# Fewer weight copies ahead of the encoder's outputs, unbroken fillers, a bias split in halves and an epsilon column in a vision tower on eight cores

## The chip, the cores and the metric

The kernel runs on all 8 cores of one Trainium2 chip, one image to a core, with the same program on each. Each core has TensorE (PE), VectorE (DVE), ScalarE (ACT), GpSimd (POOL) and SyncE (SP), which issues every transfer. Each engine takes its own instructions in the order written; semaphores order the engines against each other. The metric is the device time of the slowest core, in microseconds (us).

## What is computed

One image of 3 x 128 x 128 becomes 64 patch tokens of 192 numbers, with two class tokens ahead of them: 66 rows. They pass an encoder with complex-valued attention and then a tower of four layers. Layers 1 and 3 of the tower add a mixture of eight experts, two of which count for each row.

```python
h = tok(x)                                   # 64 patches @ W + b + positions, 2 class rows
h = h + attn(layernorm(h))                   # encoder: softmax(|complex scores|), 12 heads of 16
h1 = layernorm(h)                            # centred, times 1/sqrt(var + 1e-5)
for i in range(4):                           # the tower, D = 192, 12 heads of 64, F = 768
    nx = rms(x, ln1[i]); x += softmax(nx@Wq @ (nx@Wk).T + bias) @ (nx@Wv) @ Wo
    nx = rms(x, ln2[i]); y = relu(nx@wi) @ wo
    if i in (1, 3):
        y += sum(cw[e] * (gelu(nx@w1[e]) @ w2[e]) for e in range(8))   # cw: two largest gates
    x += y
out = h + rms(x, ln_f)                       # rms: w * x / sqrt(mean(x*x) + 1e-6)
```

## The kernel before

All 66 rows lie on partitions, so each product is one row of tiles; the work is a chain of small stages. Every projection weight is a matrix of 128 x 1152 numbers of four bytes, one of the 52 entries of `SPLITS`; the text calls the m-th of them matrix m. In layer 0 they are 0 and 1 (query and key, in halves), 2 (value), 3 and 4 (dense block), in layer 1 5 to 7 (query, key, value), 8 onward (dense block and experts).

For precision a weight enters TensorE as a high and a low part. SP loads it into one of eight `raw` slots, of which the seventh and eighth are the tiles `tokw` and `wc_sb`, free once the embedding and the encoder's products are done. ScalarE copies it to the high part (`high_parts`, `hi_ready`); then VectorE or POOL subtracts that from the raw weight (`low_parts`, line 281). `LOW_BY_POOL` says which of the two makes a matrix's low part, and `POOL_LOWS`, `DVE_LOWS` and `HIGHS` up to which matrix each engine goes at each place of a layer. SP reloads the slot of matrix m with matrix m + 8 when the low part of m is done (line 324).

The order around the change, engine by engine:

- TensorE: fillers (`warmth`, products of a zero tile that nobody reads), the relative-position bias for all distances, the patch embedding, the transposes of the centred rows, the encoder's products, scores, transposed probabilities and context; then for each layer the bias into the scores' banks (`bias_in`), `x_transposes`, the query and key projections (`rows_main`, `rows_rest`), attention, output projection, and the blocks.
- ScalarE: `x_main(0)`, copies of matrices 0 and 1, `q_tok`, the other copies of the encoder, matrix 2, the squares of the scores, their roots, the exponentials, the copies of the transposed probabilities; then matrices 3 to 6, and only then `x_main(1)`, which makes the first 128 rows of `xT_hi` for layer 0.
- VectorE: bias columns out of PSUM (line 911), embedding sums, centring, `k_tok`, low parts of 0 and 1, magnitudes, maxima and their subtraction from `prob` (lines 997 and 999), low part of 2, the sums of the exponentials and their inverses (928, 929), the normalised context (1008), residual (1009), centring (914 to 917); then `x_tail(1)`, the scaling of `h` (1018), `q_tok` (1022).
- POOL: constants, the zero tile of the fillers, roots (`inverse_root`, lines 349 and 350: an add of epsilon, then a power), the bias split into high and low part (375, 377) and its share of the low parts. In layer 0 it makes those of matrices 3 to 5, waits for `diag_ready` (attention's inverse sums), makes 6 and 7, and then the root for the second norm; behind that 8 and 9.
- SP: inputs, weights 0 to 2, then it waits for the bias columns, stores them to DRAM, waits for the store and loads them back skewed (lines 333 to 335), and goes on with the weights.

The main lines that set the order of ScalarE and of the bias:

```python
            split_at = high_parts(0, 2)          # ahead of q_tok
            split_at = high_parts(split_at, 3)   # ahead of the squares
            split_at = high_parts(split_at, 7)   # ahead of x_main(1)
            pool.wait_ge(pT_ready, 2)
            nc.gpsimd.tensor_tensor(bias_split[:, 1], bias[:, :], bias_split[:, 0].bitcast(F32), ALU.subtract).then_inc(bias_ready, 1)
```

## Time and profile before

| | |
|---|---|
| median of 3 runs | 194.28 us (193.44 to 194.43) |
| the profiled execution's own time | 192.59 us |
| its span, the slowest core (0) | 191.0 us |
| spans of the other cores | 186.5 to 190.9 us |
| busy on core 0: PE, DVE, ACT, POOL | 174.4, 107.5, 116.3, 121.4 us |

The profile is of one execution. Its page and the timelines are those of core 0, the slowest, unless another is named. Busy times overlap, and a share of busy time is a mean over stages with different limits. A line of the timeline gives a start and a duration; in square brackets stands how long the engine idled before and what released it. The granted clock of TensorE has two levels in these rows, 1.00 (2.4 GHz) and 0.50 (1.2 GHz).

### The profile page before, as it was taken

The numbers are of one execution on the slowest core, as the hardware profiler recorded it, in microseconds if no ns is written. First come the engines' busy times: TensorE is split into PE (matmuls) and PEld (weight loads), VectorE is DVE, ScalarE is ACT, GpSimd is POOL, SyncE is SP. The second block draws the span as 40 slices with busy tenths as digits, with TensorE's granted clock in tenths as the row PEclk, the third lists the DMA queues.
The fourth block names the chain that finished last, engine by engine and source line by source line (L and its number), as shares of the span: only waits on it lengthen the run. The fifth ranks groups of instructions, "written<-read, shape, count | busy, mean of one in ns | idle before, by whom it ended". The sixth has DMA issues, their size and how long they took to land.

```text
span 191.0 us, 4662 instructions; the slowest of 8 cores (186.5 to 191.0 us)
## 1 busy us (share of the span) xinstructions
PE 174.4 (91%) x1489; PEld 120.9 (63%) x1489; DVE 107.5 (56%) x256; ACT 116.3 (61%) x190; POOL 121.4 (64%) x84
## 2 busy tenths in 40 slices
PE   5895997799989989999999999898999999999990
PEld 1532563476656766677788967665576668778890
DVE  0134973236333273889999723632327389999562
ACT  3017975456767666599765746676567469993200
POOL 5010135950899955079999949599895408999601
PEclk9999696589999999999999999999999999999999
DMA  4993999993176574308999997635846330820000
GB/s 102 247 293 111 202 299 329 320 362 140 20 225 179 197 219 145 137 5 236 282 291 331 338 353 254 219 109 196 233 153 237 127 125 10 258 106 3 0 3 11
DMA packets 9979, 35.36 MB, mean 185 GB/s; under 512 B 1973, under 2 KB 2595, under 8 KB 9957
## 3 DMA queue, kind: packets, MB, share of 16 engines
q1 hardware_dynamic: 9957, 35.07, 59.0%
q8 instruction: 13, 0.21, 0.4%
q14 instruction: 9, 0.07, 0.1%
HBM read 35.01 MB, written 0.06 MB: 184 GB/s over the span
## 4 chain that ended last, share of the span: by engine, by line
PE 65%; DMA 12%; issue 5%; POOL 5%; SPq 4%; DVE 3%; ACT 3%; POOLq 0%; ACTq 0%; DVEq 0%
PE big L410 46%; PE sc L410 10%; PE tp L473 7%; DMA tokw<-weights 7%; DMA bias_rows<-bias_cols 5%; POOL split L281 4%; SPq L329 2%; ACT v_tok L747 1%; DVE rc L928 1%; DVE inv_diag L1030 1%; SPq L307 1%; ACT hid L858 1%; POOL rstd L350 1%; PE tp L468 0%; PE tp L410 0%
## 5 line engine op out<-in xcount | busy, mean ns | idle before, releaser
L281 POOL TENSOR_TENSOR split<-raw,split 128x1152 fp32r<-128x1152 f32 x27 | 81.2, 3032 | 10.2 <-DVE cw L947 6.0
L744 ACT ACTIVATE split<-raw 128x1152 fp32r<-128x1152 f32 x40 | 45.1, 1162 | 5.4 <-DMA raw<-weights 5.4
L410 PE MATMUL big<-split,xT_hi 128*66 128x384 f32 (+1 forms) x192 | 36.6, 364 | 2.7 <-ACT xT_hi L747 2.7
L281 DVE TENSOR_TENSOR split<-raw,split 128x1152 fp32r<-128x1152 f32 x13 | 26.2, 2024 | 2.2 <-POOL rstd L350 1.0
L410 PEld LDWEIGHTS big<-split,xT_hi 128*66 128x66 f32 (+1 forms) x192 | 16.6, 140 | 16.9 <-issue 14.2
L410 PE MATMUL big<-split,hidT_hi 128*66 128x192 f32 x240 | 25.4, 255 | 0.8 <-ACT hidT_hi L744 0.8
L410 PEld LDWEIGHTS big<-split,hidT_hi 128*66 128x66 f32 x240 | 21.7, 137 | 5.0 <-issue 4.8
L281 POOL TENSOR_TENSOR split<-wc_sb,split 128x1152 fp32r<-128x1152 f32 x6 | 18.2, 3032 | 8.1 <-DVE cw L947 6.1
L410 PE MATMUL big<-split,xT_lo 128*66 128x384 f32 (+1 forms) x96 | 21.3, 347 | 0.0
L410 PE MATMUL big<-warm 128*128 128x512 bf16 x56 | 18.5, 461 | 1.7 <-POOL warm L352 1.7
L858 ACT ACTIVATE hid<-big,rstd 66x384 f32<-66x384 f32 x20 | 10.7, 577 | 11.1 <-PE big L410 8.7
L410 PE MATMUL big<-split,hidT_lo 128*66 128x192 f32 x120 | 14.0, 252 | 0.0
L1064 DVE CAST hidT_hi<-tp 128x198 fp32r<-128x198 f32 x36 | 11.3, 355 | 4.3 <-PE tp L473 3.9
L924 DVE TENSOR_TENSOR hidT_lo<-tp,hidT_hi 128x198 fp32r<-128x198 f32 x40 | 12.5, 353 | 2.0 <-ACT hidT_hi L744 2.0
L1022 DVE TENSOR_SCALAR q_tok<-big,rstd 66x384 f32<-66x384 f32 x8 | 4.9, 613 | 15.1 <-PE big L410 15.1
L281 POOL TENSOR_TENSOR split<-tokw,split 128x1152 fp32r<-128x1152 f32 x3 | 8.0, 2651 | 7.5 <-DVE inv_diag L1030 7.5
L473 PE MATMUL tp<-ident,hid 66*128 66x66 f32 x120 | 11.3, 228 | 0.8 <-ACT hid L858 0.8
L349 POOL TENSOR_SCALAR rstd<-ms 66x1 f32<-66x1 f32 x9 | 1.9, 215 | 15.6 <-ACT sq L778 15.3
L410 PEld LDWEIGHTS big<-split,hidT_lo 128*66 128x66 f32 x120 | 11.7, 137 | 0.0
L410 PE MATMUL sc<-split,xT_hi 128*66 128x384 f32 (+1 forms) x64 | 11.7, 352 | 0.0
L473 PEld LDWEIGHTS tp<-ident,hid 66*128 66x128 f32 x120 | 9.6, 142 | 3.1 <-issue 2.9
L410 PEld LDWEIGHTS big<-split,xT_lo 128*66 128x66 f32 (+1 forms) x96 | 9.6, 140 | 2.6
(157 smaller groups left out, 272.4 us busy)
## 6 DMA issues: line engine op xcount, KB each, us to landing
raw<-weights SPq DMA_DIRECT2D x40, 576.0 KB, 5.8
tokw<-weights SPq DMA_DIRECT2D x6, 576.0 KB, 4.3
wc_sb<-weights SPq DMA_DIRECT2D x6, 576.0 KB, 4.9
o_raw<-weights SPq DMA_DIRECT2D x4, 576.0 KB, 9.0
wc_sb<-wcomplex SPq DMA_DIRECT2D x1, 768.0 KB, 7.0
tokw<-tok_w SPq DMA_DIRECT2D x3, 192.0 KB, 4.5
bias<-bias_rows SPq DMA_DIRECT2D x1, 204.2 KB
patch_sb<-patches SPq DMA_DIRECT2D x1, 198.0 KB, 2.7
```

Of the source, the lines that this page charges most:

```text
L281: engine.tensor_tensor(w[:, 1, :], raw[m % RAW_SLOTS][:, 0:SLOT], w[:, 0, :].bitcast(F32), ALU.subtract).then_inc(lo_ready[parity], 1)
L307: sp.dma_start(tokw_sb[:, ks, :], tok_w[:, ks, :]).then_inc(in_tok[part], 16)
L329: sp.dma_start(raw[m % RAW_SLOTS][:, 0:SLOT], weights[at]).then_inc(w_loaded[m % RAW_SLOTS], 16)
L350: return nc.gpsimd.tensor_tensor(dst, dst, exponent[:, :], ALU.pow)
L410: return nc.tensor.matmul(out_ap, lhsT, rhs, start=first, stop=last, **kw)
L473: last = nc.tensor.transpose(bank_ap[:, n * S:(n + 1) * S], src[:, j * 128:(j + 1) * 128], ident[0:S, 0:S])
L744: return nc.scalar.activation(dst, src, ACT.Copy)
L747: return nc.scalar.activation(dst, src, ACT.Identity, scale=scalar)
L858: nc.scalar.activation(hid[n % 2][:, b * HALF:(b + 1) * HALF], hid_banks(e)[b][0:S, 0:HALF], ACT.Gelu if e else ACT.Relu, scale=rstd[:, k: ...
L924: return nc.vector.tensor_tensor(dst, whole, hi.bitcast(F32), ALU.subtract)
L1022: nc.vector.tensor_scalar(tok["q"][:, half * HALF:(half + 1) * HALF], big[2 * half][0:S, 0:HALF], rstd[:, k:k + 1], None, ALU.mult).then_i ...
L1064: nc.vector.tensor_copy(hi[:, part_of[part], :], tiles(tp[part])).then_inc(hTd_ready, 1)
```

## The change

- ScalarE copies one matrix ahead of `q_tok` instead of two, matrix 1 ahead of the squares, matrix 2 between the exponentials and the copies of the transposed probabilities, and 3 to 5 ahead of `x_main(1)`. All its later copies shift by one matrix.
- VectorE makes one low part ahead of the magnitudes and two behind the subtraction. Low parts of matrices 6 and 9 go from POOL to VectorE: 6 in layer 0 ahead of the wait for the second norm's root, 9 in layer 1 ahead of the wait for the first norm's root.
- POOL only copies the high part of the bias, behind the last subtraction; VectorE makes the low part in halves, one between the two inverse sums and one ahead of layer 0's `q_tok`, and `bias_in` waits for its own half. POOL waits for both ahead of its low parts.
- The scaling of `h` by the norm goes from VectorE to ScalarE.
- At the start VectorE clears the fillers' tile, twelve fillers run in one piece ahead of the embedding, the bias product follows the embedding, and ScalarE copies its columns out. The encoder has more fillers, layer 0 has 11 and 2 instead of 4 and 1 ahead of its transposes, the later layers have fewer.
- For the last norm a column beside the rows holds the root of D times epsilon, so that the sum of squares contains it and POOL's add falls away.

```diff
-LOW_BY_POOL = {m for m in range(len(SPLITS)) if 3 <= m < 14 or 27 < m < 40 or m % 2 and m > 14}
-POOL_LOWS = ((6, 8, 10), (13, 14, 14), (32, 34, 36), (39, 40, 40))
-DVE_LOWS = (3, 15, 28, 41)
-HIGHS = ((8, 9, 11, 12, 14), (15, 16, 18, 18), (32, 33, 35, 36, 38), (39, 40, 42, 42))
+LOW_BY_POOL = {m for m in range(len(SPLITS)) if 3 <= m < 14 and m not in (6, 9) or 27 < m < 40 or m % 2 and m > 14}
+POOL_LOWS = ((5, 6, 9), (13, 14, 14), (32, 34, 36), (39, 40, 40))
+DVE_LOWS = ((0, 7), (10, 15), (0, 28), (0, 41))
+HIGHS = ((7, 8, 10, 11, 13), (14, 15, 17, 18), (32, 33, 35, 36, 37), (38, 39, 41, 42))
...
             pool.wait_ge(bias_loaded, 16)
-            done(nc.gpsimd.tensor_copy(bias_split[:, 0], bias[:, :]))
-            pool.wait_ge(pT_ready, 2)
-            nc.gpsimd.tensor_tensor(bias_split[:, 1], bias[:, :], bias_split[:, 0].bitcast(F32), ALU.subtract).then_inc(bias_ready, 1)
+            pool.wait_ge(sub_ready, 2)
+            nc.gpsimd.tensor_copy(bias_split[:, 0], bias[:, :]).then_inc(bias_hi_ready, 1)
...
+            pool.wait_ge(bias_ready, 2)
             split_at = 0
...
+            pool.wait_ge(xt_full, 2 * k)
+            nc.gpsimd.memset(h_pad[:, D:D + 1], float(D * EPS_RMS) ** 0.5).then_inc(eps_ready, 1)
             pool.wait_ge(ms_ready, k - 1)
-            inverse_root(rstd[:, k:k + 1], ms[:, k:k + 1], EPS_RMS).then_inc(rstd_ready, 1)
+            nc.gpsimd.tensor_tensor(rstd[:, k:k + 1], ms[:, k:k + 1], exponent[:, :], ALU.pow).then_inc(rstd_ready, 1)
...
             pe.wait_ge(warm_ready, 1)
-            warmth(6, big[0])
-            pe.wait_ge(in_bias, 16)
-            mm(tp[1][0:H, 0:BIAS_COLS], rel_sb[:, :], oneh_sb[:, :], True, True).then_inc(bias_full, 1)
-            warmth(2, big[0])
+            warmth(12, big[0])
...
             last.then_inc(emb_full, 1)
+            pe.wait_ge(in_bias, 16)
+            mm(tp[1][0:H, 0:BIAS_COLS], rel_sb[:, :], oneh_sb[:, :], True, True).then_inc(bias_full, 1)
             warmth(6, big[0])
...
                 bias_in(0)
                 if layer == 0:
-                    warmth(4, big[0])
+                    warmth(11, big[0])
                     pe.wait_ge(cvar_ready, 2)
-                    warmth(1, big[0])
+                    warmth(2, big[0])
                 else:
-                    warmth(4 if layer - 1 in MOE_LAYERS else 2, big[0])
+                    warmth(2, big[0])
                 x_transposes(k, h_pad)
-                warmth(2, big[0])
+                warmth(1 if layer else 2, big[0])
...
+            act.wait_ge(bias_full, 1)
+            copy(bias_cols[:, :], tp[1][0:H, 0:BIAS_COLS]).then_inc(bias_cols_ready, 1)
             x_main(0)
-            split_at = high_parts(0, 2)
+            split_at = high_parts(0, 1)
...
-            split_at = high_parts(split_at, 3)
+            split_at = high_parts(split_at, 2)
...
                 nc.scalar.activation(prob[:, g], prob[:, g], ACT.Exp).then_inc(exp_ready, 1)
+            split_at = high_parts(split_at, 3)
             for g in range(2):
                 transposed_probs(0, g)
-            split_at = high_parts(split_at, 7)
+            split_at = high_parts(split_at, 6)
...
+                else:
+                    act.wait_ge(rstd_ready, 2)
+                    act.wait_ge(xt_full, 4)
+                    scaled(h[:, :], h[:, :], rstd_ln[:, 1:2]).then_inc(h_scaled, 1)
...
-            mean_square(NORMS - 1)
+            act.wait_ge(eps_ready, 1)
+            act.wait_ge(*residual_done(NORMS - 1))
+            nc.scalar.activation(sq_eps[:, :], h_pad[:, 0:D + 1], ACT.Square, scale=float(D) ** -0.5,
+                                 accum_out=ms[:, NORMS - 1:NORMS]).then_inc(ms_ready, 1)
...
+            def bias_low(half):
+                dve.wait_ge(bias_hi_ready, 1)
+                nc.vector.tensor_tensor(bias_split[:, 1, half], bias[:, half], bias_split[:, 0, half].bitcast(F32), ALU.subtract).then_inc(bias_ready, 1)
...
-            split_at = low_parts(nc.vector, dve, 0, 0, 2)
+            split_at = low_parts(nc.vector, dve, 0, 0, 1)
...
-            for g in range(2):
-                done(inverse_sums(g, g + 1))
+            done(inverse_sums(0, 1))
+            bias_low(0)
+            done(inverse_sums(1, 2))
...
                 x_tail(k)
+                if layer:
+                    split_at = low_parts(nc.vector, dve, 0, split_at, DVE_LOWS[layer][0])
+                dve.wait_ge(rstd_ready, k + 2)
                 if layer == 0:
-                    dve.wait_ge(rstd_ready, 2)
-                    done(nc.vector.tensor_scalar(h[:, :], h[:, :], rstd_ln[:, 1:2], None, ALU.mult))
-                dve.wait_ge(rstd_ready, k + 2)
+                    bias_low(1)
...
                 x_tail(k)
+                if layer == 0:
+                    split_at = low_parts(nc.vector, dve, 0, split_at, DVE_LOWS[layer][1])
                 dve.wait_ge(rstd_ready, k + 2)
-                split_at = low_parts(nc.vector, dve, 0, split_at, DVE_LOWS[layer])
+                if layer:
+                    split_at = low_parts(nc.vector, dve, 0, split_at, DVE_LOWS[layer][1])
```

The encoder's own fillers go from 5, 3, 3, 2, 2, 1, 1 to 6, 4, 3, 3, 4, 4, 2, 2, with a wait for the first two squares behind the 6, and two new ones stand ahead of the wait for `q_tok`.

## Rows read from the trace of the kernel before

**Rows 1.** Spans of the cores: us from first to last instruction, mean granted clock.

```profile
core 0: 191.0 us, clock 0.962
...
core 6: 186.5 us, clock 0.986
core 7: 190.9 us, clock 0.980
```

**Rows 2.** Chain of waits, core 0: start us, us, what was waited for or ran.

```profile
6.89 10.38 DMA bias_rows<-bias_cols
...
20.55 12.49 DMA tokw<-weights
```

**Rows 3.** Timeline, core 0: start us, us, engine, line, what, [idle before <-releaser].

```profile
34.20 0.30 ACT L747 ACTIVATE xT_hi<-tp,feat_sb 128x66 fp32r<-128x66 f32 x1
...
34.64 1.52 PE L410 MATMUL big<-split,xT_hi 128*66 128x384 f32 x4 [2.46 <-ACT xT_hi L747]
...
42.73 0.88 PE L410 MATMUL big<-split,xT_hi 128*66 128x384 f32 x4
```

**Rows 4.** Timeline, core 6: start of the layer-0 projections and of the value projection.

```profile
32.32 0.89 PE L410 MATMUL big<-split,xT_hi 128*66 128x384 f32 x4
...
38.29 0.88 PE L410 MATMUL big<-split,xT_hi 128*66 128x384 f32 x4
```

**Rows 5.** Busy time by stretch, core 0: us and count; granted clock, DMA share, GB/s last.

```profile
29.80:33.00 3.20, 2.38 (x8) 0.74 (x5) 0.91 (x4) 1.25 (x2) 2.12 (x6) 0.50 1.02 328
```

**Rows 6.** Timeline, core 0, encoder.

```profile
14.14 1.16 ACT L744 ACTIVATE split<-raw 128x1152 fp32r<-128x1152 f32 x1 [1.60 <-DMA raw<-weights]
...
15.75 1.16 ACT L744 ACTIVATE split<-raw 128x1152 fp32r<-128x1152 f32 x1 [0.45 <-DMA raw<-weights]
...
24.17 0.57 DVE L999 TENSOR_TENSOR prob<-prob,mx 66x396 f32<-66x396 f32 x1
24.27 1.10 ACT L809 ACTIVATE prob<-prob 66x396 f32<-66x396 f32 x2
24.66 1.35 DVE L281 TENSOR_TENSOR split<-raw,split 128x1152 fp32r<-128x1152 f32 x1
...
27.37 0.56 DVE L928 TENSOR_REDUCE rc<-prob 66x6 f32<-66x396 f32 x1 [0.60 <-DVE rc L929]
...
28.39 0.35 DVE L1008 TENSOR_TENSOR sq<-big,rc 66x192 f32<-66x192 f32 x1 [0.17 <-DVE rc L929]
...
28.83 0.55 PE L410 MATMUL sc<-bias_split,flip_r 66*66 66x198 f32 x4 [0.40 <-POOL bias_split L377]
...
30.90 0.32 PE L466 MATMUL tp<-ident,h_pad 66*128 66x66 f32 x1
```

**Rows 7.** Timeline, core 7, ScalarE: its copy of matrix 5.

```profile
32.32 1.17 ACT L744 ACTIVATE split<-raw 128x1152 fp32r<-128x1152 f32 x1 [1.28 <-DMA raw<-weights]
```

**Rows 8.** Timeline, core 0: six fillers at the start, six behind the embedding.

```profile
1.73 2.72 PE L410 MATMUL big<-warm 128*128 128x512 bf16 x6 [1.73 <-POOL warm L352]
...
9.96 1.46 PE L410 MATMUL big<-warm 128*128 128x512 bf16 x6
```

**Rows 9.** The page's groups: count, busy us, mean ns, idle before and releaser.

```profile
L281 POOL TENSOR_TENSOR split<-tokw,split 128x1152 fp32r<-128x1152 f32 x3 | 8.0, 2651 | 7.5 <-DVE inv_diag L1030 7.5
```

**Rows 10.** Timeline, core 0, second norm of layer 0 and first of layer 1.

```profile
54.79 0.58 ACT L858 ACTIVATE hid<-big,rstd 66x384 f32<-66x384 f32 x1 [1.22 <-POOL rstd L350]
...
60.41 0.56 POOL L350 TENSOR_TENSOR rstd<-rstd,exponent 66x1 f32<-66x1 f32 x1
...
61.70 0.61 DVE L1022 TENSOR_SCALAR q_tok<-big,rstd 66x384 f32<-66x384 f32 x1 [1.57 <-PE big L410]
```

**Rows 11.** Timeline of POOL, core 0, experts of layer 1.

```profile
85.16 7.55 POOL L281 TENSOR_TENSOR split<-raw,split 128x1152 fp32r<-128x1152 f32 x2
```

**Rows 12.** Timeline of POOL, core 0, the last root.

```profile
187.64 0.21 POOL L349 TENSOR_SCALAR rstd<-ms 66x1 f32<-66x1 f32 x1 [7.93 <-ACT sq L778]
188.00 0.56 POOL L350 TENSOR_TENSOR rstd<-rstd,exponent 66x1 f32<-66x1 f32 x1
```

More of the change, by code:

```diff
@@ L350, in inverse_root @@
                 return nc.gpsimd.tensor_tensor(dst, dst, exponent[:, :], ALU.pow)
-            nc.gpsimd.memset(warm[:, :], 0.0).then_inc(warm_ready, 1)
             nc.gpsimd.memset(exponent[:, :], -0.5)
@@ L526, in _ @@
             pe.wait_ge(v_ready, 1)
-            warmth(5, big[3])
+            warmth(6, big[3])
+            pe.wait_ge(csq_ready, 2)
+            warmth(4, big[3])
             pe.wait_ge(csq_ready, 4)
@@ L554, in _ @@
                     warmth(2, big[0])
-                    pe.wait_ge(bias_ready, 1)
                 def bias_in(half):
+                    if layer == 0:
+                        pe.wait_ge(bias_ready, half + 1)
                     for parity in range(2):
@@ L660, in _ @@
                 k = ln_no(layer, 2)
-                warmth(3, sc[1])
+                warmth(1 if layer else 3, sc[1])
                 x_transposes(k, h_pad)
-                warmth(2, sc[1])
+                warmth(1 if layer else 2, sc[1])
                 def dense_rows_out():
@@ L668, in dense_rows_out @@
                     firsts, seconds = range(KT // 2), range(KT // 2, KT)
-                    warmth(3, sc[0])
+                    warmth(2 if layer else 3, sc[0])
                     pe.wait_ge(hid_a_ready, hid_a_count(layer, 0))
@@ L966, in add_block @@
                 dve.wait_ge(acc_done, n + 1)
-            bias_columns()
+            def bias_low(half):
+                dve.wait_ge(bias_hi_ready, 1)
+                nc.vector.tensor_tensor(bias_split[:, 1, half], bias[:, half], bias_split[:, 0, half].bitcast(F32), ALU.subtract).then_inc(bias_ready, 1)
+            nc.vector.memset(warm[:, :], 0.0).then_inc(warm_ready, 1)
             dve.wait_ge(in_rows, 16)
@@ L1044, in _ @@
                 x_tail(k)
+                if layer == 0:
+                    split_at = low_parts(nc.vector, dve, 0, split_at, DVE_LOWS[layer][1])
                 dve.wait_ge(rstd_ready, k + 2)
-                split_at = low_parts(nc.vector, dve, 0, split_at, DVE_LOWS[layer])
+                if layer:
+                    split_at = low_parts(nc.vector, dve, 0, split_at, DVE_LOWS[layer][1])
                 for e in range(blocks_of(layer)):
```

19 lines of the change are left out of this document (10 added, 9 removed).

## The prediction

> **What bounds the kernel now.** I read the spans of the cores first, then the chain of waits of the slowest core, then the timelines of the stretch in which the cores differ. The cores' spans run from 186.5 to 191.0 us [rows 1]. The chain of core 0 spends 12.49 us on one weight transfer that ends at 33.04, behind which only one ScalarE copy stands ahead of the layer-0 projections [rows 2]. Those start at 34.64 because TensorE waited 2.46 us for `xT_hi` [rows 3]: ScalarE takes its work in order, and `high_parts(split_at, 7)` stands ahead of `x_main(1)`, so the transposed rows wait for matrix 6 (`tokw`), which nobody needs there. Matrix m here is the m-th entry of `SPLITS`.
>
> Take the first matmul of the layer-0 value projection as a mark. On core 0 it starts at 42.73 and the span ends 148.3 us later [rows 1, 3]; on core 6 it starts at 38.29 and the span ends 148.2 us later [rows 1, 4]. So all behind the mark costs every core the same, and the difference of cores lies ahead of it. Ahead of it two things cost: when the projections start (34.64 on core 0, 32.32 on core 6), and the clock they run at (from start to mark 8.09 us on core 0 and 5.97 us on core 6 [rows 3, 4]). Core 0 was granted 0.50, the 1.2 GHz level, throughout the stretch from 29.8 to 33.0 [rows 5], which ran into the projections; ahead of it TensorE had waited for POOL's split of the bias [rows 6].
>
> **The change, ahead of the mark.** Matrix 6 moves behind `x_main(1)`, so the last copy ahead of it is that of matrix 5. On core 7, where transfers came latest, this copy starts at 32.32 and takes 1.17 us [rows 7]. So `xT_hi` can start at 33.4 and the projections 0.44 later (34.20 to 34.64 on core 0 is the same hand-over [rows 3]), at 33.9. That is the forecast's start for the slowest core, if the rows are ready by then.
>
> Are they? *ScalarE in the encoder.* One weight copy goes from ahead of `q_tok` to behind it. ScalarE was free at 15.30, waited 0.45 us for the transfer and copied until 16.91 [rows 6]; `q_tok` now starts some 1.5 us earlier. The maxima are subtracted (second `prob` subtraction, end 24.74 [rows 6]) then at about 23.2. The front's new order (12 fillers in one piece, the bias matmul behind the embedding, its copy on ScalarE) I cost at nothing: ScalarE had 1.60 us of idle time ahead of its first weight copy, waiting for a transfer [rows 6]; without that cover its lateness would come through one for one. The bias columns reach SP a few us later, but their store, issued at 6.89, ended only at 17.27 [rows 2], behind the weights issued ahead of it; so everything SP issues behind that wait stays where it is, as long as the store is issued while those are in flight.
>
> *VectorE gives this back.* From the end of the second subtraction to the normalised context (L1008) it took 28.39 - 24.74 = 3.65 us, with one low part of 1.35 in it and a gap of 0.60 beside POOL's bias split [rows 6]. Now there are two low parts, and the second waits for matrix 2's copy, which ScalarE makes only behind both exponentials (their end, 25.37, was 0.63 behind the subtraction [rows 6]): 0.63 + 1.16 + 0.1 = 1.9 us, against 1.35, so 0.6 of wait; then 1.35; then half of the bias low part, 0.57 (the subtraction is of the same shape [rows 6]); the gap goes with POOL's split. 3.65 + 0.6 + 1.35 + 0.57 - 0.60 = 5.6 us. L1008 comes at 23.2 + 5.6 = 28.8, against 28.39. The gain of the encoder is spent.
>
> *Fillers.* The first bias half is ready 0.9 us ahead of L1008, its matmuls take 0.55 [rows 6], so 11 + 2 fillers start at about L1008 - 0.3. Six took 2.72 us at the low and 1.46 at the high level [rows 8], 0.45 and 0.24 each. Thirteen are 3.2 us or 5.9 us. The transposes came 2.5 us behind L1008 before (30.90 [rows 6]); now 2.9 at the high level and 5.6 at the low one. The fillers' own stretch follows the same short matmuls as before, so I expect the low level for part of it and take 3.9: transposes at 32.7, projections 0.76 later (a transpose of 0.32 and the hand-over of 0.44 [rows 3, 6]), at 33.5 on a core like core 0, with the clock back at the high level. Put beside the 33.9 of matrix 5: the slowest core starts at about 33.9, and 5.97 us later is its mark, 39.8, against 42.73: 2.9 us gained. The ends: 1.3 (the low level comes back, as it cost core 0 8.09 - 5.97) and 4.4 (the mark where core 6 had it).
>
> Scaling `h` on ScalarE frees VectorE just ahead of `q_tok`; the second bias half takes its place there, 0.57 us behind a root that comes well ahead of the projection. POOL's low parts now wait for it; that lateness goes into the 7.5 us that POOL idled behind them for the diagonal [rows 9].
>
> **Behind the mark.** *Roots.* In layer 0 POOL's low parts of 2.65 us stood ahead of the root, and ScalarE waited 1.22 us for it [rows 9, 10]. Two of POOL's lows there go to VectorE, one just ahead of the root's users in layer 0, one in layer 1. If VectorE's low part lets POOL's small root run beside it, `hid` starts when its projection is done; that lies inside the 1.22 us, and I take half, 0.6 us earlier. But VectorE starts its 1.35 us about when the root's input arrives, and in the mixture-of-experts part two lows of POOL beside VectorE's took 7.55 us, against 2 x 2.65 alone [rows 9, 11]: one engine stands still while the other runs. Then the root ends as late as before (gain 0, at worst 0.2 lost). In layer 1 the root was on time: pow at 60.41 for 0.56 us, while `q_tok` at 61.70 waited for TensorE alone [rows 10]. A low part begun a little ahead of the pow and held against it for most of 1.35 us puts `q_tok` at about 62.1: 0.4 lost (between 0 and 0.6). I take 0 and +0.4, since the rows of the meeting engines are the nearest.
>
> The Trainium skill has a rule here that speaks against this edit: "SBUF — State Buffer", section "Who interferes with whom", says that a VectorE instruction with two SBUF inputs and a GpSimd instruction that reads SBUF exclude each other for the whole instruction, by order of issue. By it the sum has no 0.6 gain; the trace agrees as far as large instructions go (7.55 against 5.3 us [rows 9, 11]), and shows none beside a root.
>
> *Fillers of later layers.* Two of four go ahead of the layer-2 transposes, one or two elsewhere; each is 0.24 us [rows 8], most stand where the engine waits anyway. I take 0.1 gained (0 to 0.5; if the clock fell for it, a projection would lose 2.1).
>
> *Epsilon column.* POOL's add goes from the tail: 187.64 to 188.00, 0.36 us gained [rows 12]. The column's memset lies far ahead. ScalarE's copies and the loads behind VectorE's lows come up to some microseconds later in layers 0 and 1; I cost them at nothing, since the layers wait for none of them in the chain; without that cover one load's landing would be the price of each.
>
> Sum: -2.9 + 0 + 0.4 - 0.1 - 0.36 = -3.0 us. The profiled execution is 192.59 us, 1.6 over its span; it becomes 189.6. The median of the runs shown is 194.28, so 191.3.
>
> **Rivals.**
> 1. *The clock falls again* (0.20): TensorE waits over a microsecond for matrix 5's copy on the slowest core, and the projections run partly at 1.2 GHz. For it: core 0's rows. Against: thirteen fillers ahead. Half of 2.1 us is lost: 192.4.
> 2. *VectorE's lows don't hold the roots up* (0.20): 0.6 gained in layer 0, nothing lost in layer 1: 190.3. For it: a root is tiny. Against: the rows above. The skill's rule above is the other case.
> 3. *Fillers at the low level throughout* (0.06), which ends slower: transposes at L1008 + 5.6 = 34.6 (for 29.0), projections at 35.4 and, at 1.2 GHz, 8.09 us to the mark: 43.5, 0.8 late, with the rest near nothing: 195.0. It decides once the projections start behind 34.64 at that level on any core. Against: full fillers brought the clock back before (core 6).
> 4. *Matrix 5 lands as late as matrix 6 did* (0.09), since eight cores load at once: the wait stays, and the rest all but cancels: 194.2.
>
> **How the numbers follow.** Forecast 191.3 with 0.45. 189.2 to 193.4 leaves out rivals 3, 4 and a small part below. About 0.5% (1 us) can be told from no change. Faster: 0.45 + 0.20 + 0.20 less a little of rival 1, 0.83; same 0.11; slower 0.06.
>
> **What would show it.** `xT_hi` of layer 0 following matrix 5's copy, not 6's; marks of all cores between 38 and 40.5; L1008 near 28.8 in spite of an earlier `q_tok`; transposes about 3.9 us behind it; pow roots starting right at the end of VectorE's low in layers 0 and 1; one POOL operation at the tail. It is wrong if the mark-to-end time differs from 148.3 by over 1 us, or if a core's mark stays above 41.5.

## The result, and the profile after

The changed kernel took 191.26 us (median of 4 runs, 190.90 to 191.62) against 193.88 for the kernel before in the same set: a ratio of 0.986 (95% interval 0.982 to 0.990). Timed again later, beside the experiments, it took 191.10 against 192.37, a ratio of 0.995 (0.991 to 0.998). So it is faster, by between half a per cent and one and a half. Ratios leave out executions in which a whole die ran slower at a lower granted clock; the medians are of all. The median of the kernel before lay between 192.28 and 193.88 in the five sets here; the changed kernel was in two of them. The profiled execution of the changed kernel took 190.96 us, 1.6 less than that of before (192.59).

Spans of the changed kernel, against 191.0 on core 0, 186.5 on core 6 and 190.9 on core 7 before [rows 1]:

```profile
core 0: 186.5 us, clock 0.999
...
core 7: 189.2 us, clock 0.991
```

Core 0 gained 4.5 us; core 7, now the slowest, gained 1.7. Its timeline (start us, us, engine, line, what, idle before and releaser), where [rows 3], [rows 6] and [rows 7] had the same steps; line numbers have moved (`L1026`, the normalised context, is the `L1008` of before; `L984` is the new `bias_low`; `L469` are the transposes):

```profile
27.75 0.19 DVE L941 RECIPROCAL rc<-rc 66x6 f32<-66x6 f32 x1
28.53 0.57 DVE L984 TENSOR_TENSOR bias_split<-bias,bias_split 66x396 fp32r<-66x396 f32 x1 [0.59 <-DVE rc L941]
...
29.24 0.90 PE L413 MATMUL sc<-bias_split,flip_r 66*66 66x198 f32 x4 [0.91 <-DVE bias_split L984]
29.94 4.17 PE L413 MATMUL big<-warm 128*128 128x512 bf16 x13
30.04 0.35 DVE L1026 TENSOR_TENSOR sq<-big,rc 66x192 f32<-66x192 f32 x1 [0.17 <-DVE rc L941]
31.55 1.16 ACT L750 ACTIVATE split<-raw 128x1152 fp32r<-128x1152 f32 x1 [0.91 <-DMA raw<-weights]
33.95 0.22 PE L469 MATMUL tp<-ident,h_pad 66*128 66x66 f32 x1
34.27 0.32 ACT L753 ACTIVATE xT_hi<-tp,feat_sb 128x66 fp32r<-128x66 f32 x1 [1.56 <-PE tp L471]
34.73 0.54 PE L413 MATMUL big<-split,xT_hi 128*66 128x384 f32 x2
...
40.57 0.54 PE L413 MATMUL big<-split,xT_hi 128*66 128x384 f32 x2
```

The mark, the first matmul of the layer-0 value projection, stands at 40.57, where the slowest core of before had 42.73 [rows 3]: the front gained 2.2 us. Read the rows from the end. The projections wait for `xT_hi`; `xT_hi` waits 1.56 us for the transposes, not for the copy of matrix 5, which began at 31.55 and had long been done; the transposes stand behind thirteen fillers that took 4.17 us. Ahead of these TensorE was idle for 0.91 us, waiting for VectorE's half of the bias. The same steps on core 0:

```profile
28.03 0.56 PE L413 MATMUL sc<-bias_split,flip_r 66*66 66x198 f32 x4 [0.89 <-DVE bias_split L984]
28.44 2.98 PE L413 MATMUL big<-warm 128*128 128x512 bf16 x13
31.25 0.22 PE L469 MATMUL tp<-ident,h_pad 66*128 66x66 f32 x1
...
32.03 0.89 PE L413 MATMUL big<-split,xT_hi 128*66 128x384 f32 x4
```

Thirteen fillers took 2.98 us there. What differs is the clock; busy time by stretch on core 7 (us and count for PE, PEld, DVE, ACT, POOL, then granted clock, DMA share, GB/s):

```profile
25.00:28.90 3.90, 3.33 (x42) 2.35 (x39) 2.69 (x5) 2.71 (x4) 0.96 (x1) 1.00 1.02 284
28.90:32.30 3.40, 3.06 (x10) 1.54 (x11) 2.58 (x9) 1.92 (x2) 0.40 (x2) 0.50 1.00 327
32.30:40.00 7.70, 7.62 (x59) 4.37 (x58) 2.65 (x7) 4.53 (x8) 5.92 (x7) 1.00 1.02 333
```

Cores 3, 6 and 7 fell to 0.50, the 1.2 GHz level, at 28.2 to 28.9, in or right behind that idle time, and stayed there while most of the fillers ran. Their transposes came 3.9 to 4.1 us behind `L1026`, those of the other five 2.4.

Behind the mark the span ends 148.6 us later where the clock stays up, against 148.3 before: 0.3 lost. The roots on core 0, GpSimd's rows and VectorE's beside them, where [rows 10] stood before:

```profile
47.98 1.43 POOL L351 TENSOR_SCALAR rstd<-ms 66x1 f32<-66x1 f32 x1 [2.06 <-ACT sq L784]
47.98 1.35 DVE L283 TENSOR_TENSOR split<-tokw,split 128x1152 fp32r<-128x1152 f32 x1
...
55.52 1.43 POOL L351 TENSOR_SCALAR rstd<-ms 66x1 f32<-66x1 f32 x1 [0.17 <-ACT sq L784]
55.52 1.35 DVE L283 TENSOR_TENSOR split<-raw,split 128x1152 fp32r<-128x1152 f32 x1
57.09 0.56 POOL L352 TENSOR_TENSOR rstd<-rstd,exponent 66x1 f32<-66x1 f32 x1
57.83 0.61 DVE L1041 TENSOR_SCALAR q_tok<-big,rstd 66x384 f32<-66x384 f32 x1 [0.97 <-POOL rstd L352]
...
64.77 1.11 DVE L1049 TENSOR_TENSOR inv_diag<-ident,rc 66x396 f32<-66x396 f32 x1
```

The root's add on 66 numbers takes 0.21 us alone [rows 12]; here it takes 1.43, as long as the low part that VectorE began in the same moment. In layer 1 `q_tok` now waits 0.97 us for the root, where before it waited for TensorE [rows 10]. GpSimd's three low parts behind that root start later too, and the last of them reaches into VectorE's `inv_diag`, 1.11 us for an operation that takes 0.57 otherwise. The tail has one GpSimd operation, as the change says:

```profile
186.20 0.54 POOL L408 TENSOR_TENSOR rstd<-ms,exponent 66x1 f32<-66x1 f32 x1 [7.87 <-ACT sq_eps L888]
```

### The profile page after: what moved, and what is told of

Its sections match the earlier page's. It is cut to its first block, busy times and chain, and to the rows that moved or that the text cites. A ratio compares the mean times of both kernels' runs of the same rounds, so it can differ in the third digit from the quotient of the medians.

```text
span 189.2 us, 4692 instructions; the slowest of 8 cores (186.5 to 189.2 us)
## 1 busy us (share of the span) xinstructions
PE 172.5 (91%) x1499; PEld 119.3 (63%) x1499; DVE 111.6 (59%) x259; ACT 116.9 (62%) x192; POOL 117.1 (62%) x80
## 4 chain that ended last, share of the span: by engine, by line
PE 67%; issue 8%; ACT 6%; DMA 5%; DVE 5%; POOL 5%; SPq 2%; POOLq 0%; ACTq 0%; DVEq 0%
PE big L413 48%; PE sc L413 10%; PE tp L476 7%; DMA raw<-weights 5%; POOL split L283 2%; POOL rstd L351 2%; ACT v_tok L753 1%; DVE rc L940 1%; DVE inv_diag L1049 1%; ACT split L750 1%; POOL rstd L352 1%; DVE mag L1007 1%; SPq L309 1%; ACT hid L871 1%; ACT xT_hi L753 1%
## 5 line engine op out<-in xcount | busy, mean ns | idle before, releaser
L283 POOL TENSOR_TENSOR split<-raw,split 128x1152 fp32r<-128x1152 f32 x26 | 78.6, 3046 | 16.2 <-DVE inv_diag L1049 8.9
L413 PE MATMUL big<-split,xT_hi 128*66 128x384 f32 (+1 forms) x192 | 35.0, 352 | 1.1 <-ACT xT_hi L753 0.4
L283 DVE TENSOR_TENSOR split<-raw,split 128x1152 fp32r<-128x1152 f32 x14 | 27.8, 1983 | 2.9 <-POOL rstd L352 1.2
L413 PEld LDWEIGHTS big<-split,xT_hi 128*66 128x66 f32 (+1 forms) x192 | 15.9, 135 | 13.4 <-issue 11.0
L413 PE MATMUL big<-warm 128*128 128x512 bf16 x74 | 21.0, 424 | 1.9 <-DVE warm L986 1.9
L413 PE MATMUL big<-split,xT_lo 128*66 128x384 f32 (+1 forms) x96 | 20.7, 339 | 0.0
L413 PEld LDWEIGHTS big<-warm 128*128 128x128 bf16 x74 | 7.3, 109 | 10.3 <-issue 6.0
L871 ACT ACTIVATE hid<-sc,rstd 66x384 f32<-66x384 f32 x16 | 8.4, 575 | 3.3 <-PE sc L413 3.2
```

The source lines that it names most:

```text
L283: engine.tensor_tensor(w[:, 1, :], raw[m % RAW_SLOTS][:, 0:SLOT], w[:, 0, :].bitcast(F32), ALU.subtract).then_inc(lo_ready[parity], 1)
L413: return nc.tensor.matmul(out_ap, lhsT, rhs, start=first, stop=last, **kw)
L871: nc.scalar.activation(hid[n % 2][:, b * HALF:(b + 1) * HALF], hid_banks(e)[b][0:S, 0:HALF], ACT.Gelu if e else ACT.Relu, scale=rstd[:, k: ...
```

## The experiments

Marks and ends below are read off the timelines of all eight cores. "Behind the mark" is from the mark to the end of the span, on cores whose clock stays up there.

**The copies' order alone** (kernel before, one edit):

```
-HIGHS = ((8, 9, 11, 12, 14), (15, 16, 18, 18), (32, 33, 35, 36, 38), (39, 40, 42, 42))
+HIGHS = ((7, 8, 10, 11, 13), (14, 15, 17, 18), (32, 33, 35, 36, 37), (38, 39, 41, 42))
-split_at = high_parts(split_at, 7)
+split_at = high_parts(split_at, 6)
```

> The kernel before, with one thing of the change alone: ScalarE's copy of matrix 6 goes behind the layer-0 copy xT_hi instead of ahead of it (and the later copies of layers 0 to 3 keep the places that the change gives them); fillers, bias, low parts and epsilon as before. Mark = first matmul of the layer-0 value projection; before, it stood at 42.73 on core 0 and 42.53 on core 7. Theory A (the copies are the step that holds the slowest cores' xT_hi): xT_hi comes one copy (1.17 us) earlier on cores 0 and 7, marks at about 41.5 and 41.4, run about 192.7 (-1.2). Rival B (the clock decides: fewer ScalarE copies ahead do not change TensorE's idle time before the projections, so they run at the low level on the same cores): marks within 0.5 of before, run 193.4 to 194.2. Rival C (the copies are all of the change's front gain of 2.2 us): marks at 40.5, run about 191.7.

Measured: 190.02 us against 192.28, ratio 0.987 (0.982 to 0.993). The latest mark was 39.8, on core 1; core 7's came at 39.17 and core 0's at 38.58. Behind the mark 148.2 to 148.5. On core 7:

```profile
30.14 1.16 ACT L744 ACTIVATE split<-raw 128x1152 fp32r<-128x1152 f32 x1 [0.83 <-DMA raw<-weights]
31.56 0.32 ACT L747 ACTIVATE xT_hi<-tp,feat_sb 128x66 fp32r<-128x66 f32 x1 [0.25 <-PE tp L466]
```

There nothing but the transposes is left ahead of `xT_hi`. On core 1, where transfers came latest, the copy of matrix 5 still is, and the projections follow at 33.93:

```profile
32.42 1.16 ACT L744 ACTIVATE split<-raw 128x1152 fp32r<-128x1152 f32 x1 [0.82 <-DMA raw<-weights]
33.49 0.30 ACT L747 ACTIVATE xT_hi<-tp,feat_sb 128x66 fp32r<-128x66 f32 x1
```

Rival C holds, with an earlier mark than it said (40.5): this one reordering is worth as much as the whole change. Everything else that the change does in the front adds nothing to it on the slowest core, whose mark is 40.57 in the changed kernel.

**Both low parts back on GpSimd:**

```
-LOW_BY_POOL = {... if 3 <= m < 14 and m not in (6, 9) or 27 < m < 40 ...}
+LOW_BY_POOL = {... if 3 <= m < 14 or 27 < m < 40 ...}
-POOL_LOWS = ((5, 6, 9), (13, 14, 14), ...
+POOL_LOWS = ((5, 6, 8), (12, 13, 14), ...
```

> The changed kernel, with the low parts of matrices 6 and 9 back on GpSimd, so that VectorE makes none ahead of the roots of layers 0 and 1 (GpSimd's order: 3, 4 behind the front; 5 behind layer 0's inverse sums; 6, 7 behind layer 0's second root; 8 to 11 behind layer 1's first). In the changed kernel mark to end is 148.55, layer 0's second root ends at mark + 12.16 and layer 1's first at mark + 19.70. Theory A (VectorE's low parts hold up the root's two tiny operations on GpSimd, 1.2 us each, and the relayed time reaches the end): layer 0's root ends at about mark + 11.4, layer 1's first at mark + 17.7, mark to end 146.8 to 147.4, run about 189.9 (-1.4). Rival B (the root was late for another reason, ScalarE's mean square or the residual sum, and the low parts only lay beside it): roots at mark + 12.1 and 19.6, mark to end 148.4 to 148.6, run as the changed kernel's 191.3. Rival C (GpSimd now has two low parts more and the expert blocks of layer 1 wait for them): roots as by A, but the x transposes of layer 2 no earlier, mark to end 148.3 or more.

Measured: 197.66 us, ratio 1.027 (1.022 to 1.033); behind the mark 153.1 to 156.4. The roots came as Theory A has them: layer 0's ended at mark + 11.05, layer 1's first at + 17.86. The time went behind them. Core 3, VectorE and GpSimd:

```profile
57.20 10.43 POOL L283 TENSOR_TENSOR split<-raw,split 128x1152 fp32r<-128x1152 f32 x4
...
64.90 3.15 DVE L1049 TENSOR_TENSOR inv_diag<-ident,rc 66x396 f32<-66x396 f32 x1
...
77.37 2.66 POOL L283 TENSOR_TENSOR split<-raw,split 128x1152 fp32r<-128x1152 f32 x1
77.57 3.68 DVE L283 TENSOR_TENSOR split<-tokw,split 128x1152 fp32r<-128x1152 f32 x1 [1.02 <-POOL rstd L352]
```

I had given GpSimd a fourth low part between layer 1's root and its inverse sums. It ran from 65.02 to 67.62, and `inv_diag` stood behind it for 2.6 us; TensorE waited 2.36 us for it and was granted 0.51 from 69.0 to 75.9. A fifth, behind the second root, held VectorE's own low part for 2.3. So a root that VectorE doesn't hold up is worth what Theory A says, but the two low parts can't simply go back: GpSimd has room for three low parts there and no more. That room is what the change bought with them.

**The low part of matrix 9 behind `q_tok`:**

```
                 x_tail(k)
-                if layer:
-                    split_at = low_parts(nc.vector, dve, 0, split_at, DVE_LOWS[layer][0])
                 dve.wait_ge(rstd_ready, k + 2)
...
                                             ALU.mult).then_inc(qd_ready, 1)
+                if layer:
+                    split_at = low_parts(nc.vector, dve, 0, split_at, DVE_LOWS[layer][0])
```

> The changed kernel, with VectorE's low part of matrix 9 in layer 1 moved from ahead of the wait for the root to behind the two scalings of q; matrix 6 in layer 0 stays ahead of its root. Theory A (that low part costs layer 1's first root 1.2 us less 0.3 that the trace of before has too): layer 1's first root ends at about mark + 18.3 (19.70 in the changed kernel), q's first scaling starts at mark + 18.9 (19.88), mark to end 147.6 to 147.8 (148.55). Rival B (the low part then falls on the maxima of the scores and moves the wait there): root at mark + 18.3, but mark to end 148.3 to 148.6. Rival C (the root is late without it): root at mark + 19.6.

Measured: 198.26 us, one execution. Layer 1's root ended at mark + 18.5 (19.70 in the changed kernel), `q_tok` began at + 19.2; then 8 us were lost, on every core. Core 3:

```profile
56.27 7.83 POOL L283 TENSOR_TENSOR split<-raw,split 128x1152 fp32r<-128x1152 f32 x3
...
60.03 5.29 DVE L283 TENSOR_TENSOR split<-raw,split 128x1152 fp32r<-128x1152 f32 x1
65.25 0.56 DVE L1045 TENSOR_REDUCE shift<-sc 66x6 fp32r<-66x396 f32 x1
...
64.00:77.50 13.50, 11.55 (x79) 8.33 (x80) 5.63 (x11) 5.71 (x10) 2.72 (x2) 0.50 0.74 208
```

VectorE's low part was ready at 60.03 and GpSimd's three ran at their lone pace, 2.61 each, to 64.10; only then came VectorE's 1.35. The maxima behind it were 4 us late, and TensorE ran at 0.50 for 13.5 us (the last row is the busy time by stretch). Rival B, at a price that none of the theories had.

**Fewer fillers ahead of layer 0's transposes:**

```
-                    warmth(11, big[0])
+                    warmth(4, big[0])
                     pe.wait_ge(cvar_ready, 2)
-                    warmth(2, big[0])
+                    warmth(1, big[0])
```

> The changed kernel, with the fillers ahead of layer 0's x transposes back to 4 and 1 (from 11 and 2); all other fillers as changed. Theory A (at the clock's low level the 13 fillers hold the transposes up on cores 3, 6 and 7, 4.0 us behind the residual's last VectorE step, and without the eight they come 2.4 behind as on the other cores): on those cores transposes 1.0 to 1.6 earlier, projections on core 7 from 34.73 to about 33.9, where the copy of matrix 5 ends, mark 39.8. Rival B (the fillers keep the clock up: with a gap of over 1 us ahead of the transposes the projections run at 0.50 on several cores): mark minus start of projections 7 to 8 us instead of 5.8 on those, slowest mark 41.5 or later. Rival C (the last wait there is xT_hi behind ScalarE's copies on all cores): starts of projections within 0.2 of the changed kernel's.

Measured: 191.30 us, one execution. Transposes 2.1 us behind `L1026` on all cores, whatever the clock; seven marks between 37.4 and 38.9: Theory A. But from the start of the projections to the mark cores 2, 4 and 5 took 7.0 us, where it is 5.8 to 5.9 in the changed kernel, and core 1, at 0.50 from 27.7 to 38.0, took 7.7; its mark is 40.89, and it sets the time: Rival B. What the eight fillers cost on one side came back on the other.

**The third low part of the encoder (matrix 2) moved out of it:**

```
-            split_at = low_parts(nc.vector, dve, 0, split_at, 3)
+            split_at = low_parts(nc.vector, dve, 0, split_at, 2)
             done(inverse_sums(0, 1))
...
+                if layer == 0:
+                    split_at = low_parts(nc.vector, dve, 0, split_at, 3)
                 dve.wait_ge(rstd_ready, k + 2)
```

> The changed kernel, with VectorE's third low part of the encoder (matrix 2) moved out of it, to between layer 0's last xT_lo and the wait for its first root. In the changed kernel VectorE's last step of the encoder residual starts between 28.3 and 30.0 (30.04 on core 7), the x transposes 2.4 behind it where the clock stays up and 4.0 where it fell. Theory A (VectorE's line is what the encoder's end stands on, and that low part, 1.35 to 1.9 us of it, lies on the path): that step starts 1.2 to 1.9 us earlier on all cores (26.5 to 28.6), but the start of the projections gains 0.5 or less on the cores where ScalarE's copy of matrix 5 ends last (1, 4, 5 and 7), and bias_low comes 1.3 later: mark on the slowest core 40.2 to 40.8, about as the changed kernel. Rival B (nothing but VectorE holds the front): slowest mark 39.0 to 39.4. Rival C (that low part fills a wait of VectorE for the exponentials): step within 0.3 of the changed kernel's.

Measured: 190.18 us, one execution. The normalised context came at 26.0 to 26.8, the transposes at 29.4 to 30.2, earlier than I had for any theory; the bias half came earlier too, and TensorE had no gap ahead of its products. Then the copy of matrix 5 decides on six cores, as Theory A says. Core 3:

```profile
29.91 0.60 PE L413 MATMUL big<-warm 128*128 128x512 bf16 x2
31.47 1.16 ACT L750 ACTIVATE split<-raw 128x1152 fp32r<-128x1152 f32 x1 [0.82 <-DMA raw<-weights]
32.98 0.70 PE L413 MATMUL big<-split,xT_hi 128*66 128x384 f32 x3 [2.48 <-ACT xT_hi L753]
```

The three cores that waited longest for it (1, 3, 5) fell to 0.50 in the projections; marks 36.4 to 39.8.

**GpSimd makes the bias's low part, in halves:**

```
-            nc.gpsimd.tensor_copy(bias_split[:, 0], bias[:, :]).then_inc(bias_hi_ready, 1)
+            done(nc.gpsimd.tensor_copy(bias_split[:, 0], bias[:, :]))
+            for half in range(2):
+                nc.gpsimd.tensor_tensor(bias_split[:, 1, half], bias[:, half], ...).then_inc(bias_ready, 1)
...
             done(inverse_sums(0, 1))
-            bias_low(0)
             done(inverse_sums(1, 2))
```

and `bias_low(1)` goes as well.

> The changed kernel with one thing of the change undone: GpSimd makes both halves of the bias's low part right behind its copy (before, it made the whole in one), VectorE none. In the changed kernel VectorE's half stands between two inverse sums of the encoder: 1.1 us from the one reciprocal's end to the next sum's start. Theory A (this is on the path): VectorE's last step of the encoder residual 1.0 to 1.2 earlier (27.6 to 28.9), projections up to 1.2 earlier on cores with the clock up, but bound by the copy of matrix 5 on cores 1, 4, 5 and 7. Rival B (GpSimd's halves are now held behind VectorE's third low part, and TensorE's bias products come later than the residual): transposes no earlier than the changed kernel's. Mark to end 148.5 to 148.6 by both.

Measured: 190.08 us, one execution; behind the mark 148.4 to 148.6 on six cores. Core 7:

```profile
25.15 2.98 POOL L379 TENSOR_TENSOR bias_split<-bias,bias_split 66x396 fp32r<-66x396 f32 x2
...
27.27 0.56 PE L415 MATMUL sc<-bias_split,flip_r 66*66 66x198 f32 x4
27.57 0.56 DVE L942 TENSOR_REDUCE rc<-prob 66x6 f32<-66x396 f32 x1 [0.59 <-DVE rc L943]
27.68 3.21 PE L415 MATMUL big<-warm 128*128 128x512 bf16 x13
...
30.73 0.22 PE L471 MATMUL tp<-ident,h_pad 66*128 66x66 f32 x1
```

VectorE gains 0.5 us by it, not 1.1: from the first reciprocal to the next sum it was idle for 0.59 us with or without the subtraction. TensorE gains more: its bias products follow the fillers at once, no core's clock fell in the front, and all transposes came 2.1 us behind the normalised context. Where Theory A puts the gain on VectorE, the clock is the larger part on cores like the three that fell in the changed kernel: 3.9 to 4.1 us from `L1026` to the transposes there.

**Does that gap let the clock fall?** The changed kernel with four fillers in it, VectorE's half of the bias left as it is:

```
                 if layer == 0:
-                    warmth(2, big[0])
+                    warmth(6, big[0])
```

> The changed kernel with four more fillers ahead of layer 0's first bias products, where TensorE in the changed kernel has nothing to do for 0.9 us until VectorE's half of the bias's low part comes; everything else, VectorE's half included, as changed. Theory A (this gap is what lets the clock fall in the front: over five runs with it 16 of 40 cores show it at 0.50 between 27 and 34 us, over two runs in which GpSimd makes that half and TensorE goes on without a gap, none of 16): gap under 0.3, no core's clock below 1.0 between 26 and 34, transposes 2.1 to 2.5 behind the residual's sum on all cores, projections of the slowest core set by the copy of matrix 5 (start 33.5 to 34.0), mark 39.3 to 39.9. Rival B (the clock falls for what came earlier, the waits around the exponentials): about 3 of 8 cores at 0.50 there as before, and on these the transposes 4 behind or later. Behind the mark nothing changes: 148.5 to 148.7 where the clock stays up.

Measured: 190.29 us against 193.13, ratio 0.987 (0.981 to 0.992). Core 7:

```profile
26.53 1.46 PE L413 MATMUL big<-warm 128*128 128x512 bf16 x6
28.02 0.56 PE L413 MATMUL sc<-bias_split,flip_r 66*66 66x198 f32 x4
28.43 2.98 PE L413 MATMUL big<-warm 128*128 128x512 bf16 x13
31.25 0.22 PE L469 MATMUL tp<-ident,h_pad 66*128 66x66 f32 x1
```

Idle time ahead of the bias products 0.03 to 0.05 us on all cores, no core below 1.0 between 26 and 34, transposes 2.4 behind everywhere, marks 37.7 to 39.0. Theory A: none of 8 cores here and none of 16 in the two runs where GpSimd makes that half, against 16 of 40 in the five runs that I had counted: the changed kernel twice, both low parts back, matrix 9 behind `q_tok` and, below, no epsilon column (22 of 56 with the runs with one low part and with none). So in the changed kernel this gap lets the clock fall. It isn't the only thing that can: in the kernel before the clock fell between 27.8 and 30.0 on all eight cores, on cores 5 and 6 with no gap ahead of the bias products, after waits of up to 0.56 us around the exponentials. And the ratio is no better than the changed kernel's first (0.986), so a gain of the whole kernel by it isn't shown.

**One low part on VectorE instead of two** (9 back on GpSimd, 6 stays):

```
+LOW_BY_POOL = {... if 3 <= m < 14 and m != 6 or ...}
+POOL_LOWS = ((6, 8, 10), (13, 14, 14), ...
```

> The changed kernel, with the low part of matrix 9 back on GpSimd and matrix 6 left with VectorE ahead of layer 0's second root; so that GpSimd has no more than three low parts between layer 1's first root and its inverse sums, it makes 3, 4 and 5 behind the front, 7 behind layer 0's inverse sums, 8 and 9 behind the second root, 10 to 12 behind layer 1's first root (the same three as in the changed kernel), 13 behind its inverse sums. Theory A (in layer 1 the low part on VectorE costs the root 1.2 us and then, since GpSimd's three low parts start later, holds the product inv_diag by another 0.5; with two lows the run before this fell because GpSimd had a fourth low part in that place): layer 0's root unchanged at mark + 12.1, layer 1's first root ends at mark + 18.3, inv_diag takes 0.6 to 0.7 (1.16 in the changed kernel, 3.15 with four low parts), layer 1's second xT_hi at mark + 32.0 (33.12), mark to end 147.4 to 147.9 (148.55), run about 0.9 us under the changed kernel's. Rival B (any low part handed back to GpSimd is paid again by VectorE): xT_hi at mark + 33 or later, mark to end 148.5 or more. Rival C (GpSimd's third low part behind the front lasts into layer 0's first inv_diag at mark + 3.1 and moves all behind it): layer 0's root at mark + 12.5 or later.

Measured: 190.36 us against 192.83, ratio 0.987 (0.982 to 0.993). Behind the mark 147.6 to 147.8 on cores 2, 3, 5 and 6, 0.9 us less than in the changed kernel: Theory A, with layer 1's root at mark + 18.5 and `inv_diag` at 0.62. Cores 0, 1, 4 and 7 lost 2 to 3.5 us in layer 0. Core 1 there, and core 6 in layer 1:

```profile
36.31 5.24 POOL L283 TENSOR_TENSOR split<-raw,split 128x1152 fp32r<-128x1152 f32 x2
...
40.35 1.64 DVE L1049 TENSOR_TENSOR inv_diag<-ident,rc 66x396 f32<-66x396 f32 x1
...
64.83 0.62 DVE L1049 TENSOR_TENSOR inv_diag<-ident,rc 66x396 f32<-66x396 f32 x1
```

On cores whose front is early, GpSimd's three low parts begin later against the mark and the third holds layer 0's first `inv_diag` (Rival C), and there TensorE's clock fell, from 42.5 on.

**No low part ahead of a root** (GpSimd 3, 4, 5; 6; 7, 8; 9 to 11; 12; VectorE 13 behind the second root of layer 1 and 14 in the expert blocks):

```
+LOW_BY_POOL = {... if 3 <= m < 13 or ...}
+POOL_LOWS = ((6, 7, 9), (12, 13, 13), ...
+DVE_LOWS = ((0, 7), (10, 14), ...
```

> The changed kernel, with no VectorE low part ahead of a root: 6 and 9 go back to GpSimd, and to make room VectorE takes matrix 13 (behind layer 1's second root, in the place of 14) and makes 14 in the expert blocks. GpSimd: 3, 4, 5; 6; 7, 8; 9 to 11; 12. Theory A (with three low parts between layer 1's first root and its inverse sums, inv_diag is free, and both roots come early): layer 0's root at mark + 11.1, layer 1's first at mark + 17.8, second xT_hi at mark + 31.5 (33.12 in the changed kernel), mark to end 146.9 to 147.6. Rival B (low 14 in the blocks makes the alternation of VectorE and GpSimd there longer by one low part of each side, 1.4 to 3.8): second xT_hi at mark + 31.5 too, but layer 2's first xT_hi no earlier than the changed kernel's mark + 70.2, mark to end 148.5 or more.

Measured: 191.50 us, one execution. On undisturbed cores layer 1's second `xT_hi` came at mark + 31.6, as expected, and 147.9 behind the mark: between the theories, as the low part of matrix 14 cost about 1.0 in the expert blocks (to layer 2's first `xT_hi` 37.95 us, where the run with one low part took 36.97). Three cores lost 3.5 in layer 0, as above.

**Without the epsilon column:**

```
-            act.wait_ge(eps_ready, 1)
-            ... accum_out=ms[:, NORMS - 1:NORMS]).then_inc(ms_ready, 1)
+            mean_square(NORMS - 1)
...
-            nc.gpsimd.tensor_tensor(rstd[:, k:k + 1], ms[:, k:k + 1], exponent[:, :], ALU.pow).then_inc(rstd_ready, 1)
+            inverse_root(rstd[:, k:k + 1], ms[:, k:k + 1], EPS_RMS).then_inc(rstd_ready, 1)
```

> The changed kernel without its epsilon column: the last mean square reads the 192 columns of h, and GpSimd adds the epsilon ahead of the last power, as before. Theory A (the column takes one step of GpSimd out of the tail): from ScalarE's last mean square to the end 0.36 us more than in the changed kernel, mark to end 148.9. Rival B (the wait moves to VectorE's product with lnf or to the store): within 0.1 of the changed kernel's 148.55.

Measured: 192.11 us, one execution; behind the mark, where the clock stays up, 149.0 instead of 148.6, 0.43 us more: Theory A.

**A version that uses what was found.** Four edits to the changed kernel: GpSimd's bias halves as above; matrix 5's copy behind layer 0's `xT_hi` too; one VectorE low part ahead of a root (7, in layer 0), none in layer 1.

```
+LOW_BY_POOL = {... if 3 <= m < 14 and m != 7 or ...}
+POOL_LOWS = ((6, 7, 10), (13, 14, 14), ...
+DVE_LOWS = ((0, 8), (10, 15), ...
+HIGHS = ((6, 7, 9, 10, 12), (13, 14, 16, 17), ...
-split_at = high_parts(split_at, 6)
+split_at = high_parts(split_at, 5)
```

> The changed kernel with four things rearranged: GpSimd makes both halves of the bias's low part, right behind its copy, and VectorE none; ScalarE's copy of matrix 5 goes behind layer 0's xT_hi too (all later copies of layers 0 and 1 one place later); VectorE makes the low part of 7 ahead of layer 0's second root and none ahead of layer 1's; GpSimd makes 3, 4, 5; 6; 8, 9; 10 to 12; 13. Theory A (VectorE's half of the bias, 1.1 us from one reciprocal to the next sum in the encoder, and the copy of matrix 5 are what the front still stands on; GpSimd may begin its three low parts 1 us earlier than in the run with one low part, so inv_diag of layer 0 is free): start of projections 30.6 to 31.2 where the clock stays up, 32 to 33 where it falls, marks 36.5 to 38.9, mark to end 147.5 to 147.8 on all cores, run about 2 us under the changed kernel's on the same chip, 0.975 to 0.983 of the kernel before. Rival B (the clock takes it: with earlier starts it falls in the projections or in layer 0's attention on some cores, as in the run with one low part): best cores as by A, slowest within 0.7 of the changed kernel's. Rival C (with the copies one place later a low part or a load comes late): mark to end 148.3 or more on all cores.

And beside it the changed kernel again:

> The changed kernel itself, timed beside the others on the same chip: ratio to the kernel before 0.983 to 0.990, mark to end 148.5 to 148.7 on cores whose clock stays up behind the mark.

Measured: 187.47 us, ratio to the kernel before 0.977 (0.973 to 0.981). The changed kernel's ratio beside it was 0.995, so this is 1.8% under it. Core 7, and two spans:

```profile
30.40 0.32 ACT L755 ACTIVATE xT_hi<-tp,feat_sb 128x66 fp32r<-128x66 f32 x1
30.86 0.88 PE L415 MATMUL big<-split,xT_hi 128*66 128x384 f32 x4
36.68 0.54 PE L415 MATMUL big<-split,xT_hi 128*66 128x384 f32 x2
...
core 1: 186.9 us, clock 0.991
core 7: 184.8 us, clock 0.998
```

All marks lie between 36.7 and 37.5. Behind the mark 148.1, not the 147.5 to 147.8 of Theory A: the third low part in the front still reaches into layer 0's first `inv_diag` (1.09 us on core 7, 0.57 alone), and on core 1 the clock fell for it, from 43.4 to 46.9, 1.7 us. The changed kernel again took 148.6 behind the mark on five cores, as expected, and 150.1 to 150.3 on the three whose clock fell there; its ratio, 0.995, missed the 0.983 to 0.990 that I had expected.

## Why the prediction came out as it did

The median was forecast at 191.3 and came at 191.26, but not by the steps. These give 189.6 for the profiled execution, which took 190.96: of -3.0 us only -1.6 came. The median agrees because the profiled execution of before lay 1.7 us under the median that the forecast was set against, and that of after lay 0.3 under its own. That the two numbers meet is luck.

- *Matrix 6's copy* was the right step, and the whole of the front's gain: alone it gives a ratio of 0.987, for the changed kernel's 0.986. There the forecast's 33.9 and 39.8 came on the slowest core (core 1: 33.93 and 39.76), behind matrix 5's copy.
- *The slowest core's start, 33.9, set by matrix 5's copy: this step failed.* On core 7 the copy began 0.8 us earlier than before (31.55, for 32.32 in [rows 7]), and the transposes at 33.95 decided, projections at 34.73, mark 40.57 instead of 39.8. I had worked the transposes out on core 0 alone, where `L1026` came at 28.82 as forecast (28.8). Core 7's came at 30.04: the core with the latest encoder is the slowest, and I took its copy from one core and its rows from another. Core 1 is the case that I had in mind: copy from 32.48 for 1.16, projections at 33.99, mark 39.81.
- *VectorE's 5.6 us from the subtraction to `L1026`* were 6.0 on core 0 (22.79 to 28.82). The gap of 0.60 that I let go with GpSimd's split stayed, 0.59, and the run without VectorE's half has it too. An earlier subtraction than forecast (22.8 for 23.2) hid it.
- *The fillers*, "3.9 behind, partly at the low level": measured 3.9 to 4.1 on three cores and 2.4 on five. The size was right for the cores that fell, its cause was not: I put the low level down to the short matmuls ahead; the run with the gap filled shows that in the changed kernel it is 0.9 us of idle time that the new wait for VectorE's `bias_low` makes. Of that wait I had named what it puts in VectorE's way, not what it puts in TensorE's.
- *Roots, 0 in layer 0 and +0.4 in layer 1: under-sized.* Against the mark `hid` of layer 0 came 0.25 later and layer 1's `q_tok` 0.9 later, 0.65 of it new. The choice of the rule was right: the engines exclude each other beside a small root too, 1.43 us for a 0.21 us add. The Trainium skill ("SBUF — State Buffer", "Who interferes with whom") has it so, and these rows agree. But I started VectorE's low part a little ahead of the power, and it starts with the add and holds the pair of both for its whole length. And I followed it no further than `q_tok`: GpSimd's later low parts reach `inv_diag`, and layer 1's second `xT_hi` is 1.1 late.
- *Later layers and the tail*, -0.1 and -0.36: the 1.1 us had become 0.3 at the end. The epsilon column gave 0.43 back, and about 0.4 came back in the later layers, where no run here takes the fillers apart from the rest.
- *Mark to end* was to differ from 148.3 by less than 1 us, and no mark to stay above 41.5; both held in the profiled execution for cores at the full clock. Core 2 took 150.3, with 0.50 from 67.7 to 71.1, behind layer 1's `inv_diag`, and by the first sign that counts against the forecast. Over seven runs with that part as changed, 9 of 56 cores lost 1.7 us so; in the kernel before, the copies alone and the three runs with a free root in layer 1, none of 40. That `inv_diag`'s 0.5 us is what lets it fall is likely by this count, but no run filled that gap by itself. The marks ran from 37.4 to 40.57, a little beyond the 38 to 40.5 named, at both ends.
- *The ends of the front's gain.* The lower one, 1.3, doesn't come out of its own terms: 2.9 less 8.09 - 5.97 is 0.8.
- *Rivals.* Fillers at the low level throughout (195.0) and matrix 5 as late as matrix 6 (194.2) didn't come. Rival 2, free roots, is excluded by the rows; the first rival came in another place: the clock fell in the fillers, ahead of the projections, not in them.

## What to carry to other kernels

Work the path out on the core that is last at each step, not on the one whose timeline is at hand. When a small operation moves to another engine, look at who waits for it: VectorE's half of the bias cost VectorE 0.5 us, and TensorE 0.9 us of idle time, behind which three cores of eight ran their fillers at half the clock. And when low parts move between VectorE and GpSimd, place each against every two-input operation of the other engine up to the next wait, as the two take turns by whole instructions.

## What the runs showed of the hardware that I had not expected

A GpSimd add on 66x1 numbers takes 0.21 us alone and 1.43 beside a VectorE low part (1.35) begun in the same moment: VectorE went first, and the add, small as it is, waited out the whole low part, in all 136 such meetings on the cores of ten runs.

The order of the starts that the trace shows didn't decide between VectorE and a row of GpSimd's low parts. VectorE's low part ready at 60.03 let the one in progress finish and then another that began at 61.5, 5.29 us in all; `inv_diag`, ready at 64.90, stood behind a low part that began at 65.02. The Trainium skill ("SBUF — State Buffer", "Who interferes with whom") says that the order of issue decides who is held; as far as a start in the trace is the issue, these rows differ, and they decide. In the expert blocks of layer 1 the two engines alternate (7.55 us for two of GpSimd's [rows 11]); what makes the difference stays open.

The granted clock fell behind 0.9 us of idle TensorE on 16 of 40 cores, and with four fillers and 0.05 us in its place on none of 8, with the same matmuls on either side of it.
